# Banded attention: DVE takes a unit's outputs behind the second maximum of the next unit

**Profile.** One profiled execution on the slowest core, in us unless ns is written; L12 is line 12 of the kernel. 1 busy time (PEld: TensorE's weight loads), 2 busy tenths in 40 slices (PEclk: granted clock), 3 DMA queues, 4 the chain that ended last, 5 costly groups with the idle time before them and its releaser, 6 DMA issues. The chain is left out here.

```text
span 1830.0 us, 49355 instructions
## 1 busy us (share of the span) xinstructions
PE 1446.4 (79%) x17813; PEld 973.8 (53%) x17813; DVE 1172.3 (64%) x2846; ACT 855.2 (47%) x1881; POOL 423.0 (23%) x582
## 2 busy tenths in 40 slices
PE   3899999999999973788888888888888836404763
PEld 2677777777777772444444444444444424204543
DVE  4877877887878643566666666666666548893332
ACT  4666666556666530455555555555555523201110
POOL 1311221211221202222222222222222100005775
PEclk9999999999999995999999999999999955557786
DMA  4000000000000001222222222222222151105673
GB/s 144 2 3 3 3 2 3 3 3 3 3 3 2 3 3 55 74 77 76 76 76 76 76 76 76 76 76 76 76 76 76 43 188 55 41 0 133 149 162 55
DMA packets 81455, 100.34 MB, mean 55 GB/s; under 512 B 14619, under 2 KB 74784, under 8 KB 76576
## 3 DMA queue, kind: packets, MB, share of 16 engines
q1 hardware_dynamic: 73632, 88.36, 16.1%
q0 software_dynamic: 7680, 9.98, 3.2%
HBM read 71.25 MB, written 26.61 MB: 53 GB/s over the span
## 5 line engine op out<-in xcount | busy, mean ns | idle before, releaser
L1266 ACT ACTIVATE b_PT<-b_bS 128x384 f32<-128x384 f32 x512 | 246.4, 489 | 315.6 <-PE b_bS L1170 307.9
L1368 DVE TENSOR_REDUCE b_nm<-b_bM 128x2 f32<-128x384 f32 x512 | 260.4, 548 | 31.5 <-PE b_bM L1147 22.4
L1142 PE MATMUL b_bM<-b_band,b_identb 128*128 128x384 bf16 x512 | 174.3, 340 | 66.4 <-DVE b_nm L1368 41.9
L1165 PE MATMUL b_bS<-b_band,b_identb 128*128 128x384 bf16 x512 | 170.0, 332 | 22.3 <-DMA b_QS<-b_MT 18.6
L1147 PE MATMUL b_bM<-b_KS,b_QS 72*128 72x192 bf16 x1024 | 171.6, 249 | 0.0
L1170 PE MATMUL b_bS<-b_QS,b_KS 128*128 128x192 bf16 x1024 | 168.1, 246 | 0.0
L644 DVE SCALAR_TENSOR_TENSOR a_y<-a_zp,a_cw,a_y 128x256 f32<-128x256 f32 x336 | 143.0, 484 | 33.3 <-ACT a_zp L445 32.1
L1377 DVE LOAD_MASK_SELECT b_den<-b_bO x64 | 0.9, 14 | 226.4 <-PE b_bO L1183 226.4
L1183 PE MATMUL b_bO<-b_PT,b_VA 128*32 128x192 f32 x2048 | 136.4, 338 | 4.2 <-ACT b_PT L1266 0.5
L1142 PEld LDWEIGHTS b_bM<-b_band,b_identb 128*128 128x128 bf16 x512 | 49.4, 97 | 160.0 <-DVE b_nm L1368 110.6
L313 PE MATMUL a_L<-a_Ti,a_AL 64*64 64x64 f32 x3072 | 110.0, 223 | 28.1 <-DVE a_o L747 19.6
(11 more groups left out here) (208 smaller groups left out, 3066.3 us busy)
## 6 DMA issues: line engine op xcount, KB each, us to landing
b_KS<-b_scratch SPq DMA_DIRECT2D x96, 192.0 KB
b_QS<-b_scratch SPq DMA_DIRECT2D x96, 192.0 KB
b_scratch<-b_parts SPq DMA_DIRECT2D x64, 192.0 KB, 2.3
e_wgu<-in_w_gu SPq DMA_DIRECT2D x48, 192.0 KB, 3.1
e_rows<-e_hw SPq DMA_DIRECT2D x32, 152.0 KB, 1.8
e_wdn<-in_w_dn SPq DMA_DIRECT2D x48, 96.0 KB, 3.6
b_ctx<-in_ctx SPq DMA_DIRECT2D x32, 128.0 KB, 2.0
out_dram<-x_residual SPq DMA_DIRECT2D x2, 2048.0 KB
```

The lines of the kernel that those rows point to most:

```text
L1142: nc.tensor.matmul(o[:, 0:2 * SPAN].rearrange("p (h k) -> p h k", h=2), identb[:, :], band[:, qt:qt + 1, :].to_broadcast([P, 2, SPAN]), st ...
L1165: nc.tensor.matmul(o[:, 0:2 * SPAN].rearrange("p (h k) -> p h k", h=2), identb[:, :], band[:, kt:kt + 1, :].to_broadcast([P, 2, SPAN]), st ...
L1266: nc.scalar.activation(PT[n % 4][:, :, :].rearrange("p h t -> p (h t)"), bS[n % 2][:, 0:2 * SPAN], ACT.Exp).then_inc(exp_s, 1)
L1368: nc.vector.tensor_reduce(nm[:, qt, 2 * hp:2 * hp + 2], bM[n % 2][:, 0:2 * SPAN].rearrange("p (h k) -> p h k", h=2), AX.X, ALU.max, negate ...
```

**Timings so far.**

- time, median of 3: 1831.22 us (1831.13 to 1832.14)
- the profiled execution: 1831.81 us, span 1830.0 us
- busy over the span: PE 1446.4 us (79%), DVE 1172.3 us (64%), ACT 855.2 us (47%), POOL 423.0 us (23%)
- 900 to 1100 us, in the attention: PE 178.58, DVE 124.58, ACT 108.58, POOL 47.74 of 200 us; granted TensorE clock 1.00
- reductions of the maxima: 512 on DVE, 260.4 us in all, 548 ns each
- `take_o`: shuffle 730 ns, copy 672 ns
- DVE ahead of the shuffle, 780 to 1470 us: 217.4 us idle in 61 units, released by the products into `bO`

**Task.**

```python
def _L0_xattn_ref(mask, encodings, w_in, b_in, w_out, b_out, w_ct, b_ct, local_size):
    N, E, T, H = (8, 64, 256, 8)
    n, e, t = mask.shape
    d = e // H
    x = jnp.transpose(mask, (0, 2, 1))
    q, k, v = jnp.split(x @ w_in.T + b_in, 3, axis=-1)
    q, k, v = (a.reshape(n, t, H, d) for a in (q, k, v))
    scores = jnp.einsum('bqhd,bkhd->bhqk', q, k) / jnp.sqrt(d)
    band = jnp.abs(idx[:, None] - idx[None, :]) <= local_size
    attn = jax.nn.softmax(jnp.where(band, scores, neg), axis=-1)
    o = jnp.einsum('bhqk,bkhd->bqhd', attn, v).reshape(n, t, e)
    o = jnp.transpose(o @ w_out.T + b_out, (0, 2, 1))
    return jnp.einsum('nit,io->not', jax.nn.relu(o) * encodings, w_ct) + b_ct[None, :, None]
```

**Patch.** DVE's `take_o(u)` stood at the end of slot u. It now stands in slot u + 1, behind the second of the eight reductions that this slot makes for unit u + 2. In the last slot, which has no reductions, it stands at the head, and the last unit's stands behind the slots. The other engines' programs are the same.

```diff
             def slot(t, k):
                 u, i, b, p = 4 * t + k, 2 * t + k // 2, k % 2, k // 2
                 first = is_first(t, k)
+                if not has_next_unit(t, k):
+                    take_o(u - 1)
                 if has_next_unit(t, k):
                     for n in range(6):
                         maximum(u + 1, n)
+                        if n == 1 and not first:
+                            take_o(u - 1)
                         if n == 1 and b == 0 and has_tile(t, k, 2):
                             norm(i + 2)
...
                 if b == 0 and has_tile(t, k, 2):
                     take_qk(i + 2)
-                take_o(u)
 
...
             run_slots(slot)
+            take_o(UNITS - 1)
             divide(UNITS - 1, 1, TILES - 1)
             add(TILES - 1)
```

**Effect.** Change in run time: +0.46%.

The changed kernel takes 1839.55 us (median of 5, 1838.62 to 1841.9) against 1831.22 us (median of 5 runs of the kernel before, 1831.04 to 1833.24): 8.3 us more, ratio 1.0046 with a 95% interval of 1.0031 to 1.0060. The profiled execution took 1839.28 us.

The account below looks back on a forecast made before the run. The prediction took DVE's unbroken chain to bound the attention slots: about 0.3 us more with b = 1 and 0.1 with b = 0, so 0.4 us times 32 pairs, 13 us more: 1844 us, range 1833 to 1855.

Parts of the forecast that it names:

- The early wait of 0.55 us: Head of an attention slot: PE's wait for the first reduction goes, but returns ahead of the fifth maximum, behind the third reduction.
- DVE starts 0.25 to 0.3 us later in the slot: Head of an attention slot: DVE's first work becomes the first maximum's reduction, starting near 1002.2 instead of 1001.92.
- DVE has no hole in this stretch: From shuffle and copy through eight reductions, DVE's work stays the same and only its start moves, so the slot isn't shortened.
- a slot with b = 1 grows by 0.3 us: The end of the eight reductions carries this slot through GpSimd's split, PE's turn and the transfer: about 0.3 us more.
- A slot with b = 0 loses 0.1 us net: The later reductions' delay is partly absorbed by earlier first scores and exponentials; the third score comes later: 0.1 us net.
- the wait for the layernorm's scale: In slots with b = 0, DVE's wait of 0.26 us should vanish as first scores and exponentials come earlier.
- the 13 us of the sum: Attention stage: 0.4 us more for each pair of units, times 32 pairs, gives 13 us more.

**Why the prediction was right in its direction and wrong in its mechanism.**

The measured outcome is 8.3 us more, 1839.55 against 1831.22 us, where 1844 us was forecast (1833 to 1855). The main cause is TensorE's clock. (A slot is the pipeline's step for one of the 64 sequences; b is 0 in every other one.) In the attention of the changed kernel the granted clock falls seven times from 2.4 to 1.2 GHz, where TensorE's (PE's) wait of 1.1 to 1.2 us for VectorE's (DVE's) third reduction ends, for 3.4 us each; each such slot takes 13.40 to 13.50 instead of 12.22 us, together 8.55 us beside the 8.5 us that the attention grew. With that wait filled by matmuls that nothing reads, the profiled run had no fall and took 1832.47 us; its ten runs had a median of 1837.11 us, so the filler alone did not bring the time back. With the loads of the next tile also issued 0.64 us earlier the median was 1832.78 us against 1831.63 for the kernel before; with the earlier loads and no filler it was 1837.35 us, with six falls.

- *The early wait of 0.55 us would be given back later.* Right. PE's wait ahead of the third maximum went, and one of 0.74 us came ahead of the fifth, behind the third reduction. In the slots with b = 0 it is 1.14 us, where the kernel before had two or three waits of 0.2 to 0.3 us.
- *DVE starts 0.25 to 0.3 us later in the slot.* Right: 0.63 us into the slot instead of 0.37.
- *DVE has no hole in this stretch, so the end of the chain moves by that amount and a slot with b = 1 grows by 0.3 us.* This step failed. The last reduction ended 6.28 us into the slot instead of 6.23, and the slot grew by 0.04 us, from 10.60 to 10.64. The group of six reductions as one line of 3.32 us had been read as unbroken; DVE was busy for 5.59 of the 5.86 us. In the new order PE refills both banks while DVE takes the outputs, and the chain from head to last reduction took 5.65 us instead of 5.86, which covers nearly all of the later start.
- *A slot with b = 0 loses 0.1 us net, with the wait for the layernorm's scale gone.* The wait of 0.26 us went; the slot became 0.06 us shorter, 12.22 instead of 12.28 us. An ordinary pair thus costs 22.86 us against 22.88, where 0.4 us more was forecast; the 13 us of the sum were not there.
- *What the sum left out.* The prediction saw the waits move and not that they gather. Taking the outputs (1.2 us) and the layernorm's statistics (0.7 us) now stand between the same two reductions, and PE's waits for reductions are 57 with a longest of 1.2 us instead of 113 with a longest of 0.5. Of the eight kernels profiled, the four that keep the long waits had 22 falls in the attention behind its first slot, each within 0.2 us of the end of such a wait, and the four that don't had none. Not each long wait brought a fall: in the changed kernel it was seven of 29, and which ones was not settled. The Trainium skill, TensorE: Matmul & The Clock Gate, "What's actually happening", has the clock gate follow how busy the array has been; the trace agrees, in that the falls (clock 0.52 between 786.56 and 790.00) come with the gathered wait and go with the filler. By that rule alone the loss is the seven falls, as measured.
- *A second loss was missed as well.* With the outputs taken at the head of a slot, DVE had work that doesn't need the next tile's loads. Now its first work is the reduction of a maximum that does. In the trace of the kernel with the late order in the slots with b = 1 alone, five slots took 12.66 to 13.00 us behind loads that were 0.30 to 0.64 us late, at full clock, and the next slots made nothing up; in the kernel before a slot of 12.53 us was followed by one of 10.35 instead of 10.60. In the profiled run of the changed kernel this makes 0.6 us. How much it makes on average is open: with the filler in place, issuing the loads 0.64 us earlier took the median from 1837.11 to 1832.78 us, but the profiled run without the earlier loads, of 1832.47 us, shows only two late slots (12.63 and 12.65 us), and none of its six runs of 1837 us and more was profiled. That late loads are what these lose is inferred, not seen. Falls of the clock in them, or the part behind the attention, which took 362.0 to 367.0 us in the eight profiled runs, are not ruled out.

The time fell inside the range by luck: a cost that was not there, 13 us, was near one that had not been thought of, 8.3 us. With the late order in the slots with b = 1 alone the kernel took 1833.63 us, where the reasoning of the prediction gives about 1841.

**What to carry to other kernels.**

Moving work within an in-order engine leaves its total alone but decides how another engine's waits are spread; several short waits for TensorE may cost less than one long one of the same work, since the granted clock can fall behind the long one. So ask of a change not only which wait ends last but how long the longest unbroken wait of TensorE becomes. At the head of a stage it is well to have work that doesn't depend on the stage's loads. And a merged row of several instructions is not proof that the engine was never idle in it: compare its busy time with its length.

**What the runs showed of the hardware that had not been expected.**

The granted clock fell to 1.2 GHz at 786.6 us of the changed kernel with PE busy for 2.33 of the 4.10 us ahead of it, with waits of 0.61 and 1.16 us; in the same slots of the kernel before, with waits of 0.61 and of 0.2 to 0.3 us, it did not fall. With the late order in the slots with b = 1 alone a single wait of 1.24 us, for loads at the end of the attention (1439.6 us), brought no fall either. The falls come unevenly: the slots that begin at 782.46 and 806.61 us have one each and take 13.50 and 13.40 us, and 22 of the 29 slots with the same wait have none. Each fall lasted 3.4 us. With ten matmuls of 0.99 us in all in the wait, the attention of the two profiled runs had no fall behind its first slot and its slots kept their length of 12.22 us.
